# Group-norm variances by token instead of by feature in a retention pass: small reciprocal, a spreading root and two more turns

## What was changed

The squares become the stationary side of two small products, so the variances come out with tokens on partitions, 16 heads for each tile, 32 numbers for the pair. VectorE adds epsilon and takes the reciprocal of those 32 columns. ScalarE's root reads each of them 8 times and writes 128x256. TensorE turns this by two transposes into PSUM, where the product with R reads it. On VectorE the mask comes ahead of the deltas, and the state scan ahead of the rotation; on ScalarE the root comes behind the spreading of v.

```diff
-    c["heads"] = np.where(hf[:, None] == hf[None, :], 1.0 / DH, 0.0)
+    c["heads"] = np.where(hf[:, None] == np.arange(NH)[None, :], 1.0 / DH, 0.0)
...
+            def root(n):
+                eng.wait_ge(sem("gn_rvar"), n + 1)
+                if due(n):
+                    eng.wait_ge(sem("rstd_turned"), n)
+                eng.activation(rstd[:].rearrange("p (h u) -> p h u", u=DH), rvar[:].rearrange("p (h o) -> p h o", o=1).broadcast_to([P, 2 * NH, DH]),
+                               ACT.Sqrt).then_inc(sem("gn_rstd"), 1)
...
-                if last:
-                    eng.wait_ge(sem("variances"), n + 1)
-                    if due(n):
-                        eng.wait_ge(sem("gn_rstd"), n)
-                    eng.activation(stdv[:], BST[:, 0:2 * P], ACT.Sqrt, bias=T("eps")).then_inc(sem("gn_std"), 1)
                 if rolled or 0 <= n + 2 < NPAIR:
                     spread_v(n + 2, q % 2)
+                if last:
+                    root(n)
...
-            def rsqrt(n):
-                eng.wait_ge(sem("gn_std"), n + 1)
+            def inverse(n):
+                eng.wait_ge(sem("variances"), n + 1)
+                eng.tensor_scalar(vare[:], BST[:, 0:2 * NH], EPS, None, ALU.add).then_inc(sem("gn_vare"), 1)
+                eng.wait_ge(sem("gn_vare"), n + 1)
                 if due(n):
-                    eng.wait_ge(sem("rn_kept"), n)
-                eng.reciprocal(rstd[:], stdv[:]).then_inc(sem("gn_rstd"), 1)
+                    eng.wait_ge(sem("gn_rstd"), n)
+                eng.reciprocal(rvar[:], vare[:]).then_inc(sem("gn_rvar"), 1)
...
             def normed(n, par):
-                eng.wait_ge(sem("gn_rstd"), n + 1)
+                eng.wait_ge(sem("rstd_turned"), n + 1)
                 eng.wait_ge(sem("r_kept"), n + 1)
                 if due(n):
                     eng.wait_ge(sem("through_wo"), n)
-                eng.tensor_tensor(rnT[:], rsb[:, par], rstd[:], ALU.mult).then_inc(sem("rn_kept"), 1)
+                eng.tensor_tensor(rnT[:], rsb[:, par], BST[:, 0:2 * P], ALU.mult).then_inc(sem("rn_kept"), 1)
...
                 if rolled or n >= 0:
-                    rsqrt(n)
+                    inverse(n)
+                if rolled or 0 <= n + 2 < NPAIR:
+                    masked(n + 2, q % 2)
                 if rolled or 0 <= n + 3 < NPAIR:
                     delta_out(n + 3, (q + 3) % QPS)
                 if rolled or n >= 0:
                     normed(n, q % 2)
-                if rolled or 0 <= n + 2 < NPAIR:
-                    masked(n + 2, q % 2)
+                if rolled or 0 <= n + 3 < NPAIR:
+                    states(n + 3, (q + 3) % QPS)
                 if rolled or n + 4 < NPAIR:
                     rotate(n + 4, q)
-                if rolled or 0 <= n + 3 < NPAIR:
-                    states(n + 3, (q + 3) % QPS)
...
-                mm(BST[:, 0:256], T("heads"), sqr[:], start=True, stop=True).then_inc(sem("variances"), 1)
+                for a in range(2):
+                    ins = mm(BST[:, a * NH:(a + 1) * NH], sqr[:, a * P:(a + 1) * P], T("heads"), start=True, stop=True)
+                ins.then_inc(sem("variances"), 1)
+
+            def turn_rstd(n):
+                eng.wait_ge(sem("gn_rstd"), n + 1)
+                for a in range(2):
+                    ins = eng.transpose(BST[:, a * P:(a + 1) * P], rstd[:, a * P:(a + 1) * P], ident)
+                ins.then_inc(sem("rstd_turned"), 1)
...
                     delta(n + 3, 1 - p, 1)
+                if last:
+                    turn_rstd(n)
                 if back:
                     within(n + 1, 1 - p)
                     cross(n + 1, 1 - p)
```

More of the change, by code:

```diff
@@ L208, in moe_retention @@
         sg = sb("sg", [P, 2, 32, 5])
-        rsb = sb("rsb", [P, 2, 2 * P]); sqr = sb("sqr", [P, 2 * P]); stdv = sb("stdv", [P, 2 * P]); rstd = sb("rstd", [P, 2 * P])
+        rsb = sb("rsb", [P, 2, 2 * P]); sqr = sb("sqr", [P, 2 * P]); vare = sb("vare", [P, 2 * NH]); rvar = sb("rvar", [P, 2 * NH]); rstd = sb("rstd", [P, 2 * P])
         rnT = sb("rnT", [P, 2 * P])
@@ L515, in spread_v, with s_out @@
                 ins.then_inc(sem("v_spread"), 1)
+            def root(n):
[4 more added lines that the diff above has]
+                               ACT.Sqrt).then_inc(sem("gn_rstd"), 1)
+            def s_out(n):
+                eng.wait_ge(sem("through_wo"), n + 1)
+                eng.activation(s_all[:, ds(2 * n, 2), :].rearrange("p a d -> p (a d)"), BST[:, 2 * P:4 * P], ACT.Copy).then_inc(sem("s_kept"), 1)
             def r_out(k, par):
@@ L550, in slot @@
                 if last:
-                    eng.wait_ge(sem("through_wo"), n + 1)
-                    eng.activation(s_all[:, ds(2 * n, 2), :].rearrange("p a d -> p (a d)"), BST[:, 2 * P:4 * P], ACT.Copy).then_inc(sem("s_kept"), 1)
+                    s_out(n)
                 if front:
```

## The computation

```python
def group_norm(R, gamma, beta, nheads):
    b, s, d = R.shape
    dh = d // nheads
    Rg = R.reshape(b, s, nheads, dh)
    mu = jnp.mean(Rg, axis=-1, keepdims=True)
    var = jnp.var(Rg, axis=-1, keepdims=True)
    Rn = (Rg - mu) * jax.lax.rsqrt(var + EPS)
    Rn = Rn * gamma.reshape(1, 1, nheads, dh) + beta.reshape(1, 1, nheads, dh)
    return Rn.reshape(b, s, d)
...
QKD = QK * D[None]
R = jnp.einsum('bhij,bjhd->bihd', QKD, V)
R = R.reshape(b, s, d)
R = group_norm(R, gamma, beta, h)
y = R @ WO
```

## Where the time went without the edit

| | |
|---|---|
| median of 3 runs | 826.99 us (824.53 to 831.58) |
| profiled execution, its own time | 827.81 us |
| its span | 825.5 us |
| granted TensorE clock, mean | 0.846 of full |
| TensorE busy (matmul) | 548.0 us, 66% |
| VectorE busy | 421.5 us, 51% |
| ScalarE busy | 337.7 us, 41% |
| GpSimd busy | 331.1 us, 40% |
| reciprocal, line 722, 32 times | 55.4 us busy, mean 1.73 us |
| group-norm reciprocals on the chain, two slots in a row | from 431.01 and from 438.01 us |

### Profiler output for the unedited kernel

One profiled execution on the slowest core, in us unless ns is written; L12 is line 12 of the kernel. 1 busy time (PEld: TensorE's weight loads), 2 busy tenths in 40 slices (PEclk: granted clock), 3 DMA queues, 4 the chain that ended last, 5 costly groups with the idle time before them and its releaser, 6 DMA issues.

```text
span 825.5 us, 24489 instructions
## 1 busy us (share of the span) xinstructions
PE 548.0 (66%) x8812; PEld 467.8 (57%) x8812; DVE 421.5 (51%) x1312; ACT 337.7 (41%) x897; POOL 331.1 (40%) x367
## 2 busy tenths in 40 slices
PE   5669971001010089999998599898988989989200
PEld 5657650000000067777777499888987978979200
DVE  7868960000001069999999334444534434544377
ACT  6647640000000057777776344443444534535222
POOL 7502347777777400000000046455545545555300
PEclk9999995555555589999999799999999999999655
DMA  7400374111111130000000057666666756766398
GB/s 215 151 14 16 102 217 133 54 52 52 56 52 52 56 118 19 19 19 19 19 19 2 7 181 236 201 220 218 227 208 216 228 193 221 240 215 197 99 266 246
DMA packets 101730, 104.86 MB, mean 127 GB/s; under 512 B 13862, under 2 KB 87089, under 8 KB 101568
## 3 DMA queue, kind: packets, MB, share of 16 engines
q1 hardware_dynamic: 88672, 83.41, 32.2%
q0 software_dynamic: 8704, 17.06, 6.3%
q10 hardware_dynamic: 4320, 3.93, 1.4%
HBM read 34.16 MB, written 24.44 MB: 71 GB/s over the span
## 4 chain that ended last, share of the span: by engine, by line
PE 41%; DVE 19%; issue 19%; another core or an unknown queue 11%; DMA 3%; ACT 3%; SPq 1%; POOL 0%; DVEq 0%; ACTq 0%; POOLq 0%
PE bank L1129 15%; PE bank L1138 13%; DVE xall L738 6%; DVE rstd L722 3%; DMA work<-y_d 3%; PE bank L1012 2%; DVE t L713 2%; PE bank L1119 2%; DVE t L709 2%; ACT work L610 1%; PE bank L996 1%; PE bank L948 1%; DVE sg L703 1%; DVE bst L648 1%
## 5 line engine op out<-in xcount | busy, mean ns | idle before, releaser
L445 POOL DMA_INDIRECT y_d<-work,yi x144 | 140.8, 977 | 331.2 <-DVE work L862 299.3
L1129 PE MATMUL bank<-work 128*128 128x256 f32 x576 | 144.7, 396 | 18.2 <-ACT work L610 16.1
L425 POOL DMA_INDIRECT xs_d<-work,posu x128 | 123.4, 964 | 58.0 <-issue 38.7
L1138 PE MATMUL bank<-work 128*128 128x128 f32 x1152 | 143.5, 278 | 3.1 <-DVE work L856 3.0
L1138 PEld LDWEIGHTS bank<-work 128*128 128x128 f32 x1152 | 135.8, 193 | 5.8 <-issue 2.8
L1129 PEld LDWEIGHTS bank<-work 128*128 128x128 f32 x576 | 107.8, 197 | 33.6 <-ACT work L610 14.9
L856 DVE TENSOR_TENSOR work<-bank,work 128x256 f32<-128x256 f32 x72 | 30.6, 425 | 169.8 <-PE bank L1138 143.2
L610 ACT ACTIVATE work<-bank,work 128x256 f32<-128x256 f32 x288 | 112.8, 481 | 0.7 <-PE bank L1129 0.7
L1012 PE MATMUL bank<-xall 128*32 128x64 f32 x2048 | 46.0, 223 | 90.3 <-issue 90.3
L603 ACT ACTIVATE work<-bank 128x256 f32<-128x256 f32 x72 | 27.7, 384 | 165.2 <-PE bank L1119 107.4
L494 ACT ACTIVATE qz<-bank,tab 128x256 f32<-128x256 f32 x128 | 50.3, 475 | 107.9 <-remote 87.1
(11 more groups left out here) (139 smaller groups left out, 819.1 us busy)
## 6 DMA issues: line engine op xcount, KB each, us to landing
work<-stagef SPq DMA_DIRECT2D x72, 578.0 KB
work<-xs_d SPq DMA_DIRECT2D x72, 132.0 KB
xall<-in_x SPq DMA_DIRECT2D x32, 256.0 KB, 3.8
work<-y_d SPq DMA_DIRECT2D x32, 256.0 KB, 4.3
out<-work SPq DMA_DIRECT2D x16, 256.0 KB, 3.5
xin<-s_all ACTq DMA_DIRECT2D x30, 128.0 KB, 2.0
y_d<-work,yi POOLq DMA_INDIRECT x144
tab<-tables SPq DMA_DIRECT2D x1, 2242.0 KB, 9.2
```

The source lines that it names most:

```text
L425: eng.indirect_dma_start(xs_d, bass.IndirectOffsetOnAxis(ap=posu[:, t, k:k + 1], axis=0), xn[:, t, :], None).then_inc(sem(f"rows_sent{j % ...
L445: eng.indirect_dma_start(y_d, bass.IndirectOffsetOnAxis(ap=yi[:, b, s:s + 1], axis=0), yb[:, b, s, :], None, bounds_check=TOPK * TOK - 1, ...
L1129: mm(BS[c][:, par * ET:(par + 1) * ET], wb[:, b, c * P:(c + 1) * P], xT[:, par], start=True, stop=True).then_inc(sem("layer1"), 1)
L1138: ins = mm(bank[:, s * DM:(s + 1) * DM], hT[:, par, c, s * P:(s + 1) * P], wb[:, b, W1W + c * DM:W1W + (c + 1) * DM], start=(c == 0), stop ...
```

## Timing with the edit

New time over old: 1.015, so slower.

The changed kernel takes 837.15 us (median of 10 runs) and the kernel before 824.87 us (median of 10): a ratio of 1.015, 95% interval 1.0113 to 1.0188. It is 12.3 us slower. The forecast was 823.5 us, with a range up to 833 us.

What follows compares the result with a forecast made beforehand. With VectorE relieved to 5.8 us a slot, TensorE (6.6 us or a little over) and a two-engine ring (6.8 us) were the bounds; 6.85 us a slot saves 0.15 us over some 24 slots, 3.6 us, giving 823.5 us, range 812 to 833.

Steps and rivals of the forecast that it cites:

- That VectorE sets the slot at first and that TensorE's list comes next: Consecutive slots before the change: VectorE, 9.96 of 10 us busy, sets 7.00 us; TensorE at 9.29 decides once VectorE is relieved.
- The slot at 6.85 us: Consecutive slots of the long stretch: 6.85 us each after the change, 0.15 us less, over some 24 slots 3.6 us.
- the ring over both engines: Second bound in each slot: scores, masks 2.46 us, deltas 0.5, hand-overs 0.2, projection to next scores; 6.8 us in all.
- The start from the busy share: TensorE's list in each slot: its busy share before the change was taken to give 6.5 us a slot.
- The small variance: TensorE's variance product in each slot: four small passes at 0.45 us in place of 0.67 us.
- The turns were put at 0.33 us: Two transposes added to TensorE's list in each slot: 0.33 us, half of the 0.66 us for four.
- Its largest term: In the ring: projection's start at 433.51 to the next scores' end at 437.36, 3.85 us, less 0.2 for the smaller variance.
- That the eight early slots stay as they are: Slots outside the long stretch: the eight early ones, like the expert layer, were to keep their time, no gain or loss.
- The strongest way to the other side: TensorE waits at the new turn for the root: slot 7.3 us, 834 us total; slower by over 1% had chance 0.18.

## Looking back

### Why the prediction was wrong

**The main cause.** The change takes its saving from VectorE and pays for it on TensorE, which had next to none to spare, with the two transposes that turn the root. A slot here is one turn of the retention's software pipeline; there are 32, each with one variance product, and some 24 of them follow each other in one long stretch after the scatter. With neither the turns nor VectorE's new order (masks ahead of deltas) TensorE sets the slot at 6.66 us, and the kernel took 0.9915 of the time before. The turns lengthen the slot by 0.37 us to 7.03 us, where VectorE's 7.00 us had stood: nothing is gained in the long stretch, and the early and the last slots get longer. Put alone into the kernel before, with nobody reading them, two such turns made it 1.0062 (1.0025 to 1.0099) times as long; left out of the changed kernel (whose values are then not the normalised ones) they brought it from 1.0113 (1.0073 to 1.0153) to 1.0036 (1.0012 to 1.006) and the 32nd variance product from 470.7 to 462.0 us. With VectorE's order of before, the kernel with turns stands at 1.0164 and the one without at 0.9915 (on two chips, each against the kernel before on its own). The new order is a second brake, which shows once the turns are gone: 1.0036 with it, 0.9915 without.

**That VectorE sets the slot at first and that TensorE's list comes next** was right: VectorE fell from 9.96 to some 8.7 of 10 us, and TensorE's list is the chain.

**The slot at 6.85 us** was 0.18 us too short; it is 7.03 us. The forecast took it from the ring over both engines, as it put TensorE's list at 6.6 us, and three terms of that list were mis-sized. The start from the busy share, 6.5 us a slot, left out that TensorE's list is only 9.8 of 10 us busy even where it sets the pace, since the next variance product waits each time for ScalarE to take the output product out of the same bank (0.22 us); the list before was 6.74 us long, as its first three slots after the scatter show. The small variance was put at a saving of 0.22 us and gave 0.08 us: its four passes of 16 columns need four loads of 128 columns, where the two passes before needed two. The turns were put at 0.33 us and take 0.37 us. The right sum is 6.74 - 0.08 + 0.37 = 7.03 us. The page "TensorE: Matmul & The Clock Gate" of the Trainium skill, section "Back-to-back issue gap", says that the spacing of passes is set by both the load and the product, and gives an isolated product of 1 to 64 columns one flat price of about 60 cycles. The trace agrees on the first: the four passes take 0.52 us from start to start, and their loads keep the load side busy for 0.54 us a slot (11.9 us over 22 slots).

**The ring over both engines at 6.8 us** (scores, masks, deltas, projection, scores again) existed, at 6.92 us: it set the slot once the turns alone were left out. Its largest term, from the projection's start to the end of the scores, was put at 3.65 us and took 3.98 us; one part of that is the end of the scores, read from a row with 58 of their 64 products. In the kernel before, the new order alone made the ring 8.01 us long and cost 3.9%.

**That the eight early slots stay as they are** is the step that failed by most. Once the pipeline was filled, TensorE waited for VectorE only once in them, for 0.3 us (between 64 and 107 us), so there was next to nothing to gain, only a longer list to pay for. At the first variance product the changed kernel is 2.5 us late (69.6 against 67.0 us), at the 6th 4.8 us (111.8 against 107.1 us), at the 8th, behind the scatter, 6.4 us (303.0 against 296.6 us). Most of the 2.5 us come from the slots that fill the pipeline, where the projections wait 6.9 us for the deltas and 4.2 us before; with VectorE's order of before they wait 4.3 us, and the first product comes at 67.8 us. Behind them, from the third variance product to the fourth, a slot took 6.7 us before and 8.3 us after: 0.3 us of it is the longer list, and the rest stands around a gap of TensorE's issue that the kernel before did not have there (start, length, operation, idle time just before):

```profile
93.47 0.27 PE L1034 MATMUL bank<-qk,sg 32*32 32x64 f32 x1 [1.07 <-issue]
```

TensorE then begins 6 and not 7 variance products ahead of the long stretch in which it starves during the scatter. A delay ahead of that stretch is not made up in it: in ten traces of nine kernels the 8th product came 189.5 to 192.1 us after the 6th.

**The last slots** were not in the sum. There nothing else is left for TensorE to do while the group norm runs, so its chain is bare. The chain of the changed kernel in the last but one slot:

```profile
462.63 0.60 PE bank L1043 x4
463.23 0.02 issue
463.25 0.20 DVE vare L729
463.46 0.02 issue
463.48 0.36 DVE rvar L733
463.84 0.02 issue
463.87 0.42 ACT rstd L522
464.29 0.04 issue
464.34 0.44 PE bank L1050 x2
464.77 1.84 PE bank L1023 x64
466.62 0.79 PE bank L1034 x22
467.40 1.00 issue
```

Before, the retention sums ran under the reciprocal; now TensorE waits 1.1 us for the root ahead of its turn and only then begins them. Here they also run at the lower of the clock's two levels, 1.2 GHz (1.84 us for 64 products that take 1.03 us in the long stretch; the granted clock is 0.63 as a mean of this interval), and a gap of 1.0 us follows that the profile puts down to issue. The last two slots took 14.0 and 12.7 us in two traces against 10.3 us. In the five traces of the table with a turned root they took 12.7 to 14.0 us, in four of the other five 10.3 to 10.8 us; the fifth, the kernel before with the new order alone, took 12.1 us, at a granted clock of 0.77 in the first of the two intervals. With the turns placed behind the sums there was no wait for the root and still 13.6 us, at a granted clock of 0.50 in the last interval. What of this loss is the wait, the gap and the clock was not separated.

**The strongest way to the other side** was named as a wait for the root at the new turn in every slot, 7.3 us. It does not happen in the long stretch: there is no idle time ahead of the turn. It happens in the last two slots alone. The time of that rival, 834 us, was nearer than the forecast, for another reason.

What stays open: the early delay is not divided among its causes. Without the turns the 8th product came at 299.1 us, 5.2 us earlier than in the changed kernel on the same chip. But the old order of VectorE in the fill, or everywhere, left it at 303.5 and 302.5 us, and the kernel with neither turns nor new order still has it at 301.1 us, against 296.6 us before, each in a single trace. That trace has 3.4 us of issue gaps between 66 and 112 us, the kernel before 1.7 us between 64 and 107 us, and no kernel was run that changes these gaps alone.

### What to carry to other kernels

An engine at 93% busy next to one at 100% need not have 7% to spare (here it had some 4%: 6.74 of 7.00 us): count its list from start to start, with the hand-over it takes part in, before giving it work. Cheaper work for one engine is worth having only if the conversion it needs (here two turns) does not land on the next in line. Ask also for the slots outside the long stretch: here those ahead of the stall had next to nothing to gain from a relieved VectorE and paid for the longer list, and in the last ones no other work hid the new steps.

### What the runs showed that was not expected

TensorE starves for some 170 us while GpSimd scatters, and what it gets done there is little and differs from trace to trace: where six variance products had been begun ahead of it, the 7th fell inside it anywhere from 181 to 294 us, and the 8th came behind it at nearly the same distance from the 6th. The cause of the starving was not tested. The reciprocal does not shrink with its columns alone: 1.73 us for 256 and 0.35 us for 32, a fifth for an eighth.
